# The close of an attention (output projection, two norms, residual) made by chunks of 512 tokens inside the last head group's steps

### Which function is being tuned?

```python
x = x + _layernorm(attn(_layernorm(x)))     # block 1: 16 heads of 8 channels, causal
x = x + _layernorm(ffn(_layernorm(x)))      # block 2: 6 layers

def attn(x):                                # 2048 x 128
    q, k, v = heads(x @ Wq + bq), heads(x @ Wk + bk), heads(x @ Wv + bv)
    att = softmax(causal(q @ k.T / sqrt(8)))
    return merge(att @ v) @ Wo + bo

def _layernorm(x, eps=1e-05):
    m, v = mean(x), var(x)                  # over the 128 channels
    return (x - m) / sqrt(v + eps)
```

### What does the change do?

- Chunk c of 512 tokens (4 tiles) is closed on its own, as three new items of the list `order`: `yT` (4 transposes into bank 0, copied by VectorE to one of two `y1T` buffers), `z` (4 tiles of projection into bank 1, and on VectorE the whole of `close(c)`: bias, norm, scaling, residual, second norm, 4 scalings), and `xT` (4 transposes into bank 2, two copies by VectorE to `resid`).
- In the last group these stand ahead of head 0 of a step: yT 0 and yT 1 before step 26, z 0 before 27, yT 2 before 30, xT 0 and z 1 before 31, xT 1 and z 2 before 35, xT 2 before 39. yT, z and xT of chunk 3 follow the whole list.
- Reciprocal square roots are made by ScalarE as exp(-0.5 ln v) on 4 columns (`scale(i)`), six of them after the exponentials of steps 28, 30, ... 38, two at the end; a load of function set 6 is put ahead of the steps.
- `kT` and `vv` are cleared by GpSimd once `kept` is complete; VectorE keeps the single columns, now after its copies to `resid`. TensorE waits for both.
- `gg`, `hT` and `xc` move within `arena`, so that `resid` and `z` lie where the last group does not read.

```diff
+CLOSE = 26
+    after = [(CLOSE, "yT", 0)]
+    for c in range(NQC - 1):
+        if c + 1 < NQC - 1:
+            after.append((CLOSE + 4 * c, "yT", c + 1))
+        after += [(CLOSE + 4 * c + 1, "z", c), (CLOSE + 4 * c + 5, "xT", c)]
+    for s, what, c in sorted(after, key=lambda i: (i[0], i[1] != "xT", i[2])):
+        at = next((n for n, i in enumerate(order) if i == (NHG - 1, "score", s, 0)), len(order) - 1)
+        order.insert(at, (NHG - 1, what, c))
+    order += [(NHG - 1, what, NQC - 1) for what in ("yT", "z", "xT")]
...
-        y1T = arena[:, 4096:6144]
+        y1T = arena[:, 10752:11776].rearrange("p (c n) -> p c n", c=2)
...
+            gp.wait_ge(oT_read, NHG * NQC)
+            gp.memset(kT, 0.0).then_inc(tiles_clear, 1)
+            gp.memset(vv, 0.0).then_inc(tiles_clear, 1)
...
+                    if k == NHG - 1 and s > CLOSE and (s - CLOSE) % 2 == 0:
+                        if (s - CLOSE - 2) // 2 < 2 * (NQC - 1):
+                            scale((s - CLOSE - 2) // 2)
+            def scale(i):
+                c = slice(4 * (i // 2), 4 * (i // 2) + 4)
+                act.wait_ge(mean_square, i + 1)
+                act.activation(stat[:, 5, c], stat[:, 4, c], ACT.Ln).then_inc(mean_log, 1)
+                act.wait_ge(mean_log, i + 1)
+                act.activation(stat[:, 2, c], stat[:, 5, c], ACT.Exp, scale=-0.5).then_inc(scale_ready, 1)
+            act.add_instruction(mybir.InstLoadActFuncSet(name=nc.get_next_instruction_name(), act_func_set_id=6))
...
+                elif what == "yT":
+                    c = i[0]
+                    if c == 0:
+                        pe.wait_ge(piece_read, NHG * NPC)
+                    pe.wait_ge(oT_read, NQC * k + c + 1)
+                    wait(pe, yT_read, c)
+                    for t in range(4):
+                        last = pe.transpose(bank[:, 0, P * t:P * t + P], kept[:, 4 * c + t, :], ident[:, :])
                     last.then_inc(yT_ready, 1)
+                elif what == "z":
+                    c = i[0]
+                    pe.wait_ge(yT_read, c + 1)
+                    wait(pe, z_read, c)
+                    for t in range(4):
+                        last = mm(bank[:, 1, P * t:P * t + P], y1T[:, c % 2, P * t:P * t + P], w_in[:, 3, :],
+                                  start=True, stop=True)
                     last.then_inc(z_ready, 1)
+                elif what == "xT":
+                    c = i[0]
+                    pe.wait_ge(x_norm, 4 * c + 4)
+                    wait(pe, resid_ready, 2 * c)
+                    for t in range(4):
+                        last = pe.transpose(bank[:, 2, P * t:P * t + P], x[:, 4 * c + t, :], ident[:, :])
                     last.then_inc(xT_ready, 1)
+
             pe.wait_ge(resid_ready, 8)
+            pe.wait_ge(small_ready, 1)
+            pe.wait_ge(tiles_clear, 2)
...
+            def close(b):
+                c = slice(4 * b, 4 * b + 4)
+                each = lambda s: stat[:, s, c].unsqueeze(2).to_broadcast([P, 4, C])
+                def chunk_norm(i, src, dst):
+                    step(ve.tensor_reduce(stat[:, 0, c], src, AX.X, ALU.add))
+                    step(ve.tensor_scalar(stat[:, 1, c], stat[:, 0, c], -1.0 / C, None, ALU.mult))
+                    step(ve.tensor_tensor(dst, src, each(1), ALU.add))
+                    step(ve.tensor_tensor(zsq[:, c], dst, dst, ALU.mult))
+                    step(ve.tensor_reduce(stat[:, 3, c], zsq[:, c], AX.X, ALU.add))
+                    ve.tensor_scalar(stat[:, 4, c], stat[:, 3, c], 1.0 / C, EPS, ALU.mult, ALU.add).then_inc(mean_square, 1)
+                    ve.wait_ge(scale_ready, i + 1)
+                ve.wait_ge(z_ready, b + 1)
+                ve.tensor_tensor(z[:, c, :], bank[:, 1, :].rearrange("p (t c) -> p t c", t=4),
+                                 b_vo[:, 1:2, :].to_broadcast([P, 4, C]), ALU.add).then_inc(z_read, 1)
+                ve.wait_ge(z_read, b + 1)
+                chunk_norm(2 * b, z[:, c], z[:, c])
+                step(ve.tensor_tensor(z[:, c], z[:, c], each(2), ALU.mult))
+                step(ve.tensor_tensor(kept[:, c, :], x[:, c, :], z[:, c], ALU.add))
+                chunk_norm(2 * b + 1, kept[:, c, :], x[:, c, :])
+                for t in range(4 * b, 4 * b + 4):
+                    ve.tensor_scalar(x[:, t, :], x[:, t, :], stat[:, 2, t:t + 1], None, ALU.mult).then_inc(x_norm, 1)
...
+                elif what == "yT":
+                    ve.wait_ge(yT_ready, i[0] + 1)
+                    wait(ve, z_ready, i[0] - 1)
+                    ve.tensor_copy(y1T[:, i[0] % 2], bank[:, 0, :]).then_inc(yT_read, 1)
+                elif what == "z":
+                    close(i[0])
+                elif what == "xT":
...
+                    ve.wait_ge(xT_ready, b + 1)
+                    ve.tensor_copy(resid[0:64, 512 * b:512 * b + 512], bank[0:64, 2, :]).then_inc(resid_ready, 1)
+                    ve.tensor_copy(resid[64:P, 512 * b + 1:512 * b + 513], bank[64:P, 2, :]).then_inc(resid_ready, 1)
```

More of the change, by code:

```diff
@@ L288, in build @@
         sq = part(H, DH)
+        gg = part(3, P)
+        hT = part(3, P)
+        xc = part(P)
+        used[0] = 8192
         resid = part(T + 1)
@@ L305, in build @@
         smax, ssum, rsum = part(H), part(H), part(H)
-        xc, logv, rstd = part(P), part(1), part(1)
+        logv, rstd = part(1), part(1)
         xsq, xcg, xn2 = (part(P) for _ in range(3))
-        gg = part(3, P)
-        hT = part(3, P)
         assert used[0] <= stage_1
@@ L388, in build @@
         resid_zero = sem("resid_zero")
+        small_ready = sem("small_ready")
+        tiles_clear = sem("tiles_clear")
         rstd_ready = sem("rstd_ready")
@@ L430, in build @@
         xn_ready = sem("xn_ready")
+        mean_square = sem("mean_square")
+        mean_log = sem("mean_log")
+        scale_ready = sem("scale_ready")
         xsq_ready = sem("xsq_ready")
@@ L720, in exps @@
                                        scale=SCALE1).then_inc(exp_done, 1)
+                    if k == NHG - 1 and s > CLOSE and (s - CLOSE) % 2 == 0:
[8 more added lines that the diff above has]
+            act.add_instruction(mybir.InstLoadActFuncSet(name=nc.get_next_instruction_name(), act_func_set_id=6))
             for k in range(NHG):
                 exps(k)
[L724 to L735, removed]
+            for i in range(2 * (NQC - 1), 2 * NQC):
+                scale(i)
+            act.wait_ge(small_ready, 1)
             def it(n, t, l):
@@ L845, in _ @@
                                ACT.Copy).then_inc(last_read, 1)
-            norm_sqrt(3)
+            norm_sqrt(1)
         @block.tensor
@@ L1262, in _ @@
                     split_maxima(k, (what, *i))
-            for b in range(4):
-                ve.wait_ge(z_ready, b + 1)
-                ve.tensor_tensor(z[:, 4 * b:4 * b + 4, :], bank[:, 4 + b, :].rearrange("p (t c) -> p t c", t=4),
-                                 b_vo[:, 1:2, :].to_broadcast([P, 4, C]), ALU.add).then_inc(z_read, 1)
-            ve.wait_ge(z_read, 4)
-            norm(1, z, z, zsq)
-            step(ve.tensor_tensor(z, z, over(4, C), ALU.mult))
-            step(ve.tensor_tensor(kept[:, :, :], x[:, :, :], z, ALU.add))
-            norm(2, kept[:, :, :], x[:, :, :], zsq)
-            for t in range(NT):
-                ve.tensor_scalar(x[:, t, :], x[:, t, :], stat[:, 4, t:t + 1], None, ALU.mult).then_inc(x_norm, 1)
-            ve.wait_ge(x_norm, NT)
+                elif what == "yT":
[5 more added lines that the diff above has]
+                elif what == "xT":
+                    b = i[0]
+                    if b == 0:
+                        ve.memset(resid[64:P, 0:1], 0.0).then_inc(resid_zero, 1)
+                        ve.wait_ge(resid_zero, 1)
+                    ve.wait_ge(xT_ready, b + 1)
+                    ve.tensor_copy(resid[0:64, 512 * b:512 * b + 512], bank[0:64, 2, :]).then_inc(resid_ready, 1)
+                    ve.tensor_copy(resid[64:P, 512 * b + 1:512 * b + 513], bank[64:P, 2, :]).then_inc(resid_ready, 1)
+            ve.wait_ge(resid_ready, 8)
             ve.wait_ge(table_ready, 6 * PHASES)
-            step(ve.memset(kT, 0.0))
-            step(ve.memset(vv, 0.0))
-            step(ve.memset(mid[:, 0:1], 0.0))
             step(ve.memset(eps, EPS))
@@ L1284, in _ @@
             step(ve.memset(below, -1e-24))
-            ve.memset(resid[64:P, 0:1], 0.0).then_inc(resid_zero, 1)
-            ve.wait_ge(resid_zero, 1)
+            ve.memset(mid[:, 0:1], 0.0).then_inc(small_ready, 1)
+            ve.wait_ge(small_ready, 1)
             s4 = bank[:, 4:6, :].rearrange("p b (k c) -> p b k c", c=2 * W)
@@ L1395, in _ @@
             ve.wait_ge(last_read, 4)
-            norm(3, x[:, :, :], z, zsq)
+            norm(1, x[:, :, :], z, zsq)
             step(ve.tensor_tensor(z, z, over(4, C), ALU.mult))
```

14 lines of the change are left out of this document (removed).

### What does the profiler show before the change?

The page is one execution under the profiler, slowest core; times in us unless marked ns, Lnnn a source line. Parts: engine busy times, 40 slices in busy tenths (PEclk is TensorE's granted clock), DMA queues, the critical chain, the costliest instruction groups (busy, mean ns, idle before and its releaser), DMA issues. The chain is left out here.

```text
span 2605.0 us, 93094 instructions
## 1 busy us (share of the span) xinstructions
PE 2248.0 (86%) x36506; PEld 1449.7 (56%) x36660; DVE 2042.2 (78%) x2644; ACT 1713.8 (66%) x3577; POOL 908.6 (35%) x502
## 2 busy tenths in 40 slices
PE   2158989899469999999989998999989999899994
PEld 1023333332237766767666666767667676676764
DVE  5248777674568888888878888888888888888884
ACT  1034566567357877777777777777767777777773
POOL 4100000000044545454444444444444444444440
PEclk8579999999789999999999999999999999999996
DMA  3410111100001112111121111211121111211110
GB/s 103 60 46 2 21 20 21 20 2 1 1 23 30 35 27 56 47 33 29 39 55 37 32 30 48 55 28 34 28 55 47 31 31 29 62 39 31 31 30 22
DMA packets 63521, 89.38 MB, mean 34 GB/s; under 512 B 20278, under 2 KB 31492, under 8 KB 63060
## 3 DMA queue, kind: packets, MB, share of 16 engines
q1 hardware_dynamic: 62470, 81.90, 13.9%
q0 software_dynamic: 608, 1.37, 0.2%
HBM read 28.48 MB, written 4.39 MB: 13 GB/s over the span
## 5 line engine op out<-in xcount | busy, mean ns | idle before, releaser
L668 POOL TENSOR_TENSOR arena<-arena 128x1024 f32<-128x1024 f32 x192 | 465.8, 2426 | 937.4 <-ACT arena L744 937.4
L719 ACT ACTIVATE arena<-bank 128x512 f32<-128x512 f32 (+3 forms) x640 | 316.9, 551 | 312.3 <-PE bank L912 162.4
L1210 DVE TENSOR_REDUCE arena<-bank 128x1 f32<-128x1024 f32 (+7 forms) x384 | 335.5, 908 | 178.0 <-PE bank L889 135.3
L985 PEld LDWEIGHTS bank<-ident,arena 128*128 128x128 f32 x3072 | 339.8, 142 | 184.2 <-issue 114.4
L769 ACT ACTIVATE arena<-bank 128x512 f32<-128x512 f32 x768 | 418.3, 603 | 23.5 <-PE bank L985 19.9
L985 PE MATMUL bank<-ident,arena 128*128 128x128 f32 x3072 | 419.9, 279 | 13.3 <-DVE arena L1320 8.3
L979 PE MATMUL bank<-wqk,arena 128*128 128x512 f32 x768 | 388.7, 630 | 28.8 <-issue 15.1
L685 POOL TENSOR_TENSOR arena<-arena 128x1024 f32<-128x1024 f32 x96 | 182.3, 1899 | 628.7 <-ACT arena L744 628.7
L744 ACT ACTIVATE arena<-bank 128x1024 f32<-128x1024 f32 x192 | 196.5, 1024 | 296.3 <-PE bank L979 293.4
L1307 DVE TENSOR_REDUCE arena<-arena 128x16 f32<-128x1024 f32 x192 | 233.4, 1216 | 144.2 <-POOL arena L674 140.2
L908 PE MATMUL bank<-arena 128*128 128x512 bf16 (+3 forms) x611 | 198.3, 363 | 63.5 <-DMA arena<-max_parts 54.0
(11 more groups left out here) (148 smaller groups left out, 3524.2 us busy)
## 6 DMA issues: line engine op xcount, KB each, us to landing
arena<-arena SPq DMA_DIRECT2D x768, 64.0 KB, 2.0
arena<-qk_parts SPq DMA_DIRECT2D x72, 128.0 KB
wqk<-in_L_ffn_Wqkv SPq DMA_DIRECT2D x12, 512.0 KB, 3.7
qk_parts<-arena SPq DMA_DIRECT2D x6, 512.0 KB, 2.6
wv<-in_L_ffn_Wqkv SPq DMA_DIRECT2D x6, 512.0 KB, 4.3
wo<-in_L_ffn_Wo SPq DMA_DIRECT2D x6, 512.0 KB, 4.0
w<-in_L_ffn_W SPq DMA_DIRECT2D x6, 341.0 KB, 3.2
out<-x SPq DMA_DIRECT2D x1, 1024.0 KB, 5.1
```

Source lines behind the costliest of these rows:

```text
L668: gp.tensor_tensor(rots[:, s], raw_qk[:, s], tab(l, t, s, 1).to_broadcast([P, H, DH]), ALU.mult).then_inc(done, 1)
L719: act.activation(ring[:, u % 8, lo:QC], bank[:, 4 + u % 3, lo:QC], ACT.Exp, scale=SCALE1).then_inc(exp_done, 1)
L985: last = pe.transpose(bank[:, out + b, P * (i % 4):P * (i % 4) + P], src[:, i].rearrange("p h d -> p (h d)"), ident[:, :])
L1210: ve.tensor_reduce(pmax[:, m, c:c + 1], src, AX.X, ALU.max).then_inc(piece_read, 1)
```

### How long did it take before?

| | us |
|---|---|
| runs of the kernel before | 2621.18, 2617.71, 2608.78 (median 2617.71) |
| the profiled execution | 2606.84 |
| its span, from the first to the last instruction | 2605.0 |
| last write of `kept` in block 1 | 674.13 to 674.42 |
| first projection of the layers | 723.60 |

### What did the forecast say?

No engine is full over the span; VectorE is the whole path of the tail. Tail gain 32.2 us, less 12.8 in the steps and 5.1 for the clock, is 14.3: 2617.7 to 2603 us, range 2589 to 2614.

### What happened to the run time?

Change in run time: -0.54%.

Over 20 runs each the changed kernel takes 2602.45 us (median, 2592.4 to 2616.7), the kernel before 2618.3 (2608.8 to 2626.0). The ratio is 0.9946, 95% interval 0.9929 to 0.9962: faster by 0.54%, which is 14.1 us by the ratio and 15.9 by the medians; the interval allows 10 to 19 us. The profiled execution took 2599.95 us.

What follows compares the result with a forecast made beforehand.

Steps and rivals of the forecast that it cites:

- The tail: From the last kept write to the layers' first projection: only chunk 3 still closed there, 49.2 to 17.0 us, gain 32.2.
- Step 26: yT 0 and yT 1 share bank 0, so the second waits for VectorE's copy: 1.9 us, all on the path.
- z 0: Chunk 0's projection at step 27: 0.95 us against 0.7 spare on TensorE, costing 0.35 us.
- Ln and Exp: ScalarE's scalings after steps 28, 32 and 36: 0.6 us each, mostly within its waits, 0.3 us in all.
- xT at 31, 35 and 39: TensorE waits for x_norm before these steps, delaying ScalarE by 3.45, 3.45 and 3.4 us: 10.3 us together.
- The clock: TensorE falls to 1.2 GHz for some 3.4 us in each of three stalls, losing 1.7 us each: 5.1 us.
- Net: Whole kernel: 32.2 us gained in the tail, less 12.8 in the steps and 5.1 for the clock: 14.3 us.
- Its time itself is free: Steps 26 to 39: VectorE has 36 us free, each close takes about 10; only making TensorE and ScalarE wait costs.
- rival 2: Stalls at xT: the clock holds through them, gain 19.4 us, 2598 us; chance 0.20.
- rival 3: Steps between stalls: the clock stays low, gain 5.6 us, 2612 us; chance 0.22.
- rival 4: ScalarE's scalings: function tables are reloaded around each Ln, making the kernel slower; chance 0.03.
- rival 5: Steps: closes wait on one another through TensorE's queue, 30 of the 32 us gone, 2616 us; chance 0.05.

Runs made afterwards that it cites:

- The undoing: The changed kernel with xT 0 and xT 1 one step later and xT 2 in the tail: median 2598.5 us, 0.9927 of the kernel before, steps 45.2 us.
- the two others that share its steps: The changed kernel with kT and vv cleared by VectorE (one run, 2610.9 us), and with 67 useless matmuls ahead of the first step (median 2612.4 us).
- the shifted kernels: Useless matmuls ahead of the first step: changed kernel with 67, 2612.4 us; two banks with 64, 2600.9, with 96, 2586.7; kernel before with 67, 2612.8.
- The improved version with two banks: The changed kernel with xT in two banks in turn, new places, xT 1 and 2 in the tail, six scalings moved: 2598.1 us, ratio 0.9924.

### Why was the prediction right, term by term?

Forecast 2603, measured 2602.5. The mechanism was the one forecast: the tail of one chunk, the waits of ScalarE at the four places, TensorE's waits there on VectorE's `x`. That the number came out to 0.5 us is luck. Steps and tail gained 17.7 us and not 14.3, mainly because the clock cost less than forecast, and the rest of the kernel, to which the prediction gave nothing, took part of that back: in the two profiles the layers are 10.5 us longer. One sign of being wrong that the prediction names, the layers' own length moving by more than a few microseconds, was thus met, and a second in one place: ScalarE's wait for the scores at step 39 was 1.77 us, under 2, because 0.93 of waiting for the mean square and Ln and Exp stand ahead of it. And the granted clock fell at one stall, not at each.

- **The tail** ("falls from 49.2 to 17.0", from the end of the last `kept` write): 18.05 measured. The projection of chunk 3 ran at 1.2 GHz, 1.0 us more, a bound that the prediction had named, and GpSimd's memset held VectorE for 0.5 us, where it had said that the clears cost nothing; the other terms came out 0.5 us shorter together. 31.1 us gained instead of 32.2.
- **Step 26**, 1.9 us: ScalarE's wait there is 2.29 where it was 0.31: 2.0. **z 0**, 0.35: 0.3. **Ln and Exp**, 0.3 in all: nothing to be seen, the waits of 0.48 took them in.
- **xT at 31, 35 and 39**, "3.45, 3.45 and 3.4", 10.3 at full clock. From the end of the exponential before (its row's start and length): 653.61 to 656.84 is 3.2; 667.08 to 671.77 is 4.7, of which 1.5 belongs to the clock; 681.15 to 684.30 is 3.2. So 9.6 at full clock. The undoing shows that the wait is the one named: a step later the first is gone.
- **The clock**, 5.1: the term that was mis-sized. In this profile the clock fell in one stall of three, for 1.5 us. It is a matter of the single execution: when the kernel ran again it fell in one too (the one at step 39, steps 51.7 us), and in the two others that share its steps in two (53.2 and 53.3 us, 1.5 to 2 us more). So 1.5 to 3.5 us, and expecting it at each gap was too much: 2.34 us at 655 left the clock at 1.00 and 2.35 us at 668 did not.
- **Net** 14.3: steps and tail gave 17.7 in this profile. The median gave 15.9, and by what the shifted kernels showed, up to 14 us either way are not the change's own: with 67 matmuls of no use ahead of it the same changed kernel gives 1.0001 of the kernel before, while the prediction's range ends at 0.9986 (2614 of 2617.7).
- "Its time itself is free", said of VectorE, with "about 10 us" a close: this version hid the mis-count behind its stalls. A chunk holds VectorE for 12.9 us with its copies and its waits for ScalarE, and as soon as the stalls were gone VectorE was the limit.
- **Rivals.** The clock does not hold everywhere (rival 2) and does not stay low for ten microseconds in the steps (rival 3), though in the second execution of the changed kernel it fell ahead of step 39, in the microsecond of 687, and read 0.50 from 688 to the end of the tail. The tables are not reloaded (rival 4); with Sqrt, where they are, the steps took 14.8 us more. The closes do not wait on one another to the extent of rival 5, though with xT one step later a little of it came up, through bank 2.

The improved version with two banks is shorter than both kernels in steps and tail (59.3 us against 69.6 and 87.3) and faster than the kernel before in every series: 0.9924, 0.9949 with 64 matmuls of no use ahead of it, 0.9898 (0.9868 to 0.9929) with 96. That its total beats the changed kernel's 0.9946 is not shown: the intervals of 0.9924 and 0.9946 overlap.

### What carries over to other kernels?

Work moved under an in-order queue costs what stands behind it while it waits, so place an item where its input is already there; here one step later, with the last of the three moved to the tail, was worth 6 us of 13, and two banks with places fitted to VectorE's own pace another 4. Add up the busy time of the engine that receives the work per period, not over the stage: 36 us free were enough for three closes, 10.2 us a period were not. And compare versions of a looped kernel by the stretches of the profile as well as by totals, since adding matmuls of no use ahead of a loop changed the total by as much as the whole change was worth.

### What did the runs show of the hardware that I had not expected?

- Gaps of TensorE of 2.34 and 2.35 us after nearly the same work: the granted clock stayed at 2.4 GHz at the one and went to 1.2 GHz at the other, for some 3 us.
- A VectorE `tensor_scalar` of 4 columns takes 0.17 us, and 0.32 to 1.92 under a GpSimd memset of 4096 columns, in eleven profiles, each time until 0.02 to 0.03 us behind that memset's end.
- A table load of 1.28 us is followed at once (0.01 us).
- The same work in steps, tail and layers behind 64 and behind 96 matmuls of no use: medians 2600.9 and 2586.7 us, in one series. Why is open.
